# A Mamba-2 block, cross-attention and experts on one core: the decay differences formed on VectorE and GpSimd instead of TensorE, and a regular step per tile

## The chip, the cores and the metric

One core of a Trainium2 chip runs the whole program. The metric is device time in microseconds (us), the median of several executions. TensorE multiplies matrices into PSUM, VectorE, ScalarE and GpSimd compute elementwise, and SyncE issues the DMA transfers. Each engine has its own instruction stream and runs it in order; semaphores written by hand in the program tie the streams together.

## The reference, cut to what matters

A decoder layer: a state-space (Mamba-2) block with 128 heads of 64 channels in 8 groups, then cross-attention, then three experts. The change is in the state-space block alone. With T = 512 tokens in chunks of 128, this is what a head computes:

```python
A_cs = jnp.cumsum(Ac, axis=-1)
L = jnp.exp(segsum(Ac))
M = jnp.einsum('bcihn,bcjhn->bcijh', Ch, Bh) * jnp.transpose(L, (0, 2, 3, 4, 1))
Y_diag = jnp.einsum('bcijh,bcjhp->bcihp', M, hc)
...
y = (Y_diag + Y_off).reshape(b, S, H_M, P_M)[:, :s] + D_res
yg = y * jax.nn.silu(gate)
ygr = ygr * jax.lax.rsqrt(jnp.mean(ygr * ygr, axis=-1, keepdims=True) + EPS)
out = jnp.einsum('bsd,od->bso', y, out_proj_w)
```

`L[i, j]` is exp(A_cs[i] - A_cs[j]) for j <= i in a chunk and 0 above the diagonal. Its exponent is the decay difference.

## The kernel before

The block loops over 8 groups (16 heads each) and in a group over 8 tiles of two heads, 128 channels (`U = 8`, index `u`). The weights are split into a high and a low part, so a projection of one tile (`project`, L751) is twelve matmuls of 128x512: three products for each of four slices. A group has 18 projections, `n` = 0 for B, 1 for C, 2 + 2u for the tile's hidden channels (hid) and 3 + 2u for its gate. They use two PSUM banks, even `n` in `proj_ps0`, odd `n` in `proj_ps1`, and the split weights stand in rings of three (`WR`).

What a tile needs, in order:

- ScalarE takes hid out of PSUM (`tap_hid`, L397), VectorE adds the other three taps of the convolution (`conv_hid`, L583, three dependent instructions), ScalarE applies silu (`silu_hid`, L411).
- TensorE transposes hid (`transposes`, L796), VectorE scales it to tokens (`to_tokens`, L602, writes `hc`), GpSimd makes the decayed copy `hcd` (`decay`, L313, two instructions) and the matrix `off_mat` (`off_matrix`, L306).
- The mixing matrix of a head, `m_mat[:, h]`: exp of the decay differences (ScalarE, `exps`, L445) times the masked product of B and C (`mix_head`, L610, VectorE).
- TensorE's `within` (L812, L817) sums the tile's y in `y_ps`; VectorE adds the skip term (`within`, L617, writes `y_tmp`).
- GpSimd multiplies by the gate (`gated_y`, L321), ScalarE rounds the result to its high part (`high_y`, L435), GpSimd forms the low part (`low_y`, L326), and TensorE's `out_proj` (L829, twelve matmuls) adds the tile to the group's output in the four banks `out_ps`.
- For the norm ScalarE squares y (`square`, L440) and GpSimd adds the squares up (`add_sq`, L333). When the group's eight tiles are in, TensorE sums over channels (`sums`, L840), GpSimd takes the power (L351), and VectorE adds the four output banks into `x_acc` (L687).
- For each projection ScalarE makes the high part of the weights (`split_hi`, L391) and VectorE the low part (`split_lo`, L573); for the output weights of a tile `scale_wo` (L428) and `low_wo` (L623) do this.

Before the change the decay differences come from TensorE: `difs` (L775, L783) writes a mask of large negative numbers into the four `out_ps` banks and adds rows in three bf16 parts of A_cs and -A_cs, four heads at a time, so four times in a group. It stands at the head of each group, among the first tiles' projections, because the banks are free only between two groups' outputs. The parts are made once in a prologue (L551 to L556), kept in DRAM and loaded for each group (`load_dif`). `exps` reads the banks.

The order on every engine is the order in which its `group` function calls these helpers. SyncE's `group` issues the loads in a fixed order too, each behind its semaphore wait. `order` in the program is thus the only schedule there is.

## Time and profile before

| | us |
|---|---|
| median of three executions | 1199.63 (1198.67 to 1204.43) |
| the profiled execution | 1207.69 |
| its span in the trace | 1205.9 |
| prologue, to the first product of B and C | 60.4 |
| eight groups | 60.4 to 882.8, 103.0 each |
| attention and experts | from 885 on, 321 |

The profiled execution took 0.7% more than the median. The span is the trace from the first to the last instruction; 1.8 us of the execution lie around it. In one group of 103.0 us TensorE is busy 99.0 us, VectorE 68.2, GpSimd 57.4 and ScalarE 51.9, at a mean granted clock of TensorE of 0.98. The view by stretches of time gives such numbers for each group, the timeline the instructions in order with the wait ahead of each and what ended it, and the view by line the shortest, the median and the longest duration of an instruction over the run. A matmul's row lasts longer than the distance to the next row's start, since matmuls overlap; distances are taken from start to start.

### The profile page before, as it was taken

What the parts mean: (1) busy time and instruction counts of PE and PEld (TensorE: products, weight loads), DVE (VectorE), ACT (ScalarE), POOL (GpSimd) and SP (SyncE); (2) the same over time, 40 slices, a digit from 0 to 9 for tenths busy, and PEclk for the clock granted to TensorE, in tenths of its full rate; (3) what the DMA queues carried; (4) which work ended last, traced back from release to release, by engine and by line L of the source; (5) the groups of instructions that cost most, each with busy time, mean ns of one, the idle gap of its engine ahead of it and who ended that gap; (6) DMA issues with size and microseconds to landing.
All of it is one profiled execution on the core that took longest, in us unless ns stands there. A gap on an engine that the chain in (4) does not pass through costs nothing. (4 is left out here: it accounts for less than half of the span.)

```text
span 1205.9 us, 19654 instructions
## 1 busy us (share of the span) xinstructions
PE 1077.8 (89%) x6462; PEld 739.8 (61%) x6478; DVE 735.4 (61%) x1109; ACT 522.1 (43%) x844; POOL 476.3 (39%) x452
## 2 busy tenths in 40 slices
PE   3499999999999999999999999999968798887996
PEld 1267767776776777678677677767743233333442
DVE  4756675675666767666666756757545588723323
ACT  1364455446446444644644554454301266640200
POOL 1037636654662674476376366537610000000000
PEclk9699999999999999999999999989979599997998
DMA  4213323322322232233133133513003611000000
GB/s 149 86 45 107 108 61 99 96 91 65 112 82 78 82 113 78 72 100 109 43 103 109 61 99 96 199 64 96 9 24 113 283 41 40 20 1 1 0 1 35
DMA packets 38144, 95.62 MB, mean 79 GB/s; under 512 B 6624, under 2 KB 14048, under 8 KB 37216
## 3 DMA queue, kind: packets, MB, share of 16 engines
q1 hardware_dynamic: 38112, 95.21, 24.3%
q8 instruction: 19, 0.31, 0.1%
q14 instruction: 13, 0.11, 0.0%
HBM read 90.86 MB, written 4.33 MB: 79 GB/s over the span
## 5 line engine op out<-in xcount | busy, mean ns | idle before, releaser
L751 PE MATMUL proj_ps<-h_hi,w_hi 128*128 128x512 f32 x576 | 231.6, 402 | 7.4 <-DVE w_lo L573 6.8
L583 DVE SCALAR_TENSOR_TENSOR conv_acc<-proj_ps,conv_w,conv_acc 128x510 f32<-128x510 f32 (+2 forms) x240 | 178.3, 743 | 79.1 <-ACT conv_acc L397 66.1
L751 PE MATMUL proj_ps<-h_lo,w_hi 128*128 128x512 f32 x576 | 226.5, 393 | 0.0
L751 PE MATMUL proj_ps<-h_hi,w_lo 128*128 128x512 f32 x576 | 226.0, 392 | 0.0
L573 DVE TENSOR_TENSOR w_lo<-w_raw,w_hi 128x512 fp32r<-128x512 f32 x144 | 106.1, 738 | 145.0 <-ACT w_hi L391 145.0
L321 POOL TENSOR_TENSOR y_tmp<-y_tmp,gate 128x512 f32<-128x512 f32 x64 | 97.0, 1516 | 195.8 <-DVE y_tmp L617 195.8
L306 POOL TENSOR_TENSOR off_mat<-off_mat,cb_off 128x512 f32<-128x512 f32 x64 | 96.3, 1505 | 94.3 <-DVE cb_off L644 94.3
L751 PEld LDWEIGHTS proj_ps<-h_hi,w_hi 128*128 128x128 f32 x576 | 109.1, 189 | 33.5 <-issue 9.8
L751 PEld LDWEIGHTS proj_ps<-h_hi,w_lo 128*128 128x128 f32 x576 | 109.0, 189 | 24.1
L751 PEld LDWEIGHTS proj_ps<-h_lo,w_hi 128*128 128x128 f32 x576 | 109.1, 189 | 21.4
L326 POOL TENSOR_TENSOR y_lo<-y_tmp,y_hi 128x512 fp32r<-128x512 f32 x64 | 82.9, 1296 | 75.5 <-ACT y_hi L435 75.5
L829 PE MATMUL out_ps<-wo_hi,y_hi 128*128 128x512 f32 x256 | 111.3, 435 | 0.0
L610 DVE TENSOR_TENSOR m_mat<-m_mat,cb 128x512 f32<-128x512 f32 x128 | 107.7, 846 | 3.7 <-ACT m_mat L445 3.7
L397 ACT ACTIVATE conv_acc<-proj_ps,conv_b,conv_w 128x512 f32<-128x512 f32 x80 | 62.2, 777 | 97.6 <-PE proj_ps L751 97.6
L829 PE MATMUL out_ps<-wo_lo,y_hi 128*128 128x512 f32 x256 | 101.4, 396 | 0.0
L829 PE MATMUL out_ps<-wo_hi,y_lo 128*128 128x512 f32 x256 | 101.2, 395 | 0.0
L1181 DVE TENSOR_REDUCE nmax<-max_ps 128x1 f32<-128x512 f32 x128 | 82.3, 686 | 28.9 <-PE max_ps L1357 27.5
L812 PE MATMUL y_ps<-m_mat,hc 128*64 128x128 f32 x1024 | 88.4, 295 | 12.5 <-POOL hcd L313 12.5
L333 POOL TENSOR_TENSOR sq_sum<-sq_sum,sq 128x512 f32<-128x512 f32 x56 | 92.1, 1645 | 4.5 <-ACT sq L440 4.5
L435 ACT CAST y_hi<-y_tmp 128x512 fp32r<-128x512 f32 x64 | 39.5, 617 | 124.9 <-POOL y_tmp L321 124.9
L411 ACT ACTIVATE hid<-conv_acc 128x512 f32<-128x512 f32 x64 | 40.5, 632 | 122.2 <-DVE conv_acc L583 122.1
L391 ACT CAST w_hi<-w_raw 128x512 fp32r<-128x512 f32 x144 | 87.8, 611 | 2.0 <-DVE lead L564 1.8
(238 smaller groups left out, 1665.4 us busy)
## 6 DMA issues: line engine op xcount, KB each, us to landing
w_raw<-in_w_main SPq DMA_DIRECT2D x72, 512.0 KB, 3.3
wo_raw<-in_w_out SPq DMA_DIRECT2D x32, 512.0 KB, 3.3
off_mat<-exp_acs SPq DMA_DIRECT2D x64, 256.0 KB, 3.4
w<-in_w SPq DMA_DIRECT2D x2, 3072.0 KB, 16.3
q_st<-q_parts_d SPq DMA_DIRECT2D x48, 64.0 KB, 2.2
early_space<-in_ctxT SPq DMA_DIRECT2D x1, 2048.0 KB, 9.1
k_st<-k_parts_d SPq DMA_DIRECT2D x48, 32.0 KB, 1.8
q_parts_d<-q_parts SPq DMA_DIRECT2D x3, 384.0 KB, 3.4
```

Of the source, the lines that this page charges most:

```text
L306: nc.gpsimd.tensor_tensor(off_mat[:, u % 2], off_mat[:, u % 2], cb_off[:].unsqueeze(1).to_broadcast([P, 2, NB, P]), ALU.mult).then_inc(off ...
L321: nc.gpsimd.tensor_tensor(y_tmp[:, u % 2, :], y_tmp[:, u % 2, :], gate[:, u % 2, :], ALU.mult).then_inc(gated, 1)
L326: nc.gpsimd.tensor_tensor(y_lo[:, u % 2, :], y_tmp[:, u % 2, :], y_hi[:, u % 2, :].bitcast(F32), ALU.subtract).then_inc(y_lo_done, 1)
L333: nc.gpsimd.tensor_tensor(sq_sum[:], sq_sum[:], sq[:], ALU.add).then_inc(sq_done, 1)
L391: nc.scalar.copy(w_hi[:, n % WR].rearrange("p k o -> p (k o)"), w_raw[:, j % WR, n % 2].rearrange("p k o -> p (k o)")).then_inc(w_hi_done, 1)
L573: nc.vector.tensor_tensor(w_lo[:, n % WR].rearrange("p k o -> p (k o)"), w_raw[:, n // 2 % WR, n % 2].rearrange("p k o -> p (k o)"), w_hi[ ...
L583: ins = nc.vector.scalar_tensor_tensor(acc[:, :, k:], src[:, :, :SEQ - k], conv_w[:, col, KC - 1 - k], acc[:, :, k:], ALU.mult, ALU.add)
L610: nc.vector.tensor_tensor(m_mat[:, h, :], m_mat[:, h, :], cb[:], ALU.mult).then_inc(m_done, 1)
L751: ins = nc.tensor.matmul(ps[:], w[:, n % WR, k, :], h[:, k, :], start=k == 0 and i == 0, stop=k == KD - 1 and i == 2)
L812: nc.tensor.matmul(y_ps[rows, cols], hc[:, u % 2, c, rows], m_mat[:, 2 * u + hh, cols], start=True, stop=c % 2 == 0)
L829: ins = nc.tensor.matmul(out_ps[t][:], y[:, u % 2, t * P:(t + 1) * P], w[:, u % 2, :], start=u == 0 and i == 0, stop=u == U - 1 and i == 2)
L1181: nc.vector.tensor_reduce(nmax[:, s, t, 2 * m + i:2 * m + i + 1], max_ps[:, i, :], AX.X, ALU.max, negate=True).then_inc(smax_done, 1)
```

## The change

The decay differences are no longer made on TensorE. A_cs goes to DRAM in one piece in fp32 (`acs_rows`), and its transpose is kept in SBUF (`acs_tok`). For each tile SyncE loads the two heads' rows, the same to all 128 partitions, straight into `m_mat` (`load_rows`, 512 KB; 8 a group instead of 8 loads of 12 KB). GpSimd subtracts `acs_tok` from the even head (`even_dif`) and VectorE from the odd head (`odd_dif`). ScalarE takes the magnitude of both heads in one instruction of 128x1024 (`magnitudes`) and then exp of its negative (`exps`, also 128x1024, two tiles in a row at every second step). Above the diagonal the result is finite, and the mask in the product of B and C removes it. The mask tile and the three bf16 parts are gone.

On TensorE `difs` is gone, and a step is now hid and gate of tile u+1, the output projection of tile u-1, the transposes of tile u+1 and y of tile u. B, C, hid and gate of the next group's first tile stand at the end of a group, as do its product of B and C and its first transposes. The other engines' orders follow: VectorE begins a step with the y of tile u-1, the two mixing matrices of tile u and the convolution of tile u+1 (whose three instructions have none between them any more), and ends it with `odd_dif`; GpSimd runs decay, gate, low part, off-diagonal matrix, the sum of squares, `even_dif`; ScalarE begins with `high_y` and does `square` after `silu_hid`. Row loads for the next group's tile u follow y of tile u. The refills of `w_raw`, `wo_raw` and `off_mat` are issued in the new order of steps.

```diff
-            def load_dif(g):
...
+            def load_rows(g, u):
+                sp.dma_start(m_mat[:, 2 * u:2 * u + 2, :],
+                             acs_rows[bass.ds(g * HG + 2 * u, 2)].unsqueeze(0).to_broadcast([P, 2, T])
+                             ).then_inc(row_loaded[u], 16)
...
+            for u in range(4):
+                load_rows(0, u)
             load_e(0, 0)
             load_e(0, 1)
+            for u in range(4, U):
+                load_rows(0, u)
...
+            def refill_tile(g, u, last):
+                sp.wait_ge(y_ready, U * g + u + 1)
+                if not last or u < U - 2:
+                    load_e(g + (u + 2) // U, (u + 2) % U)
+                if not last:
+                    load_rows(g + 1, u)
...
+            def even_dif(g, u):
+                pool.wait_ge(row_loaded[u], 16 * g + 16)
+                row = m_mat[:, 2 * u, :].rearrange("p (c t) -> p c t", c=TT)
+                nc.gpsimd.tensor_tensor(row, row, acs_tok[:, :, bass.ds(g * HG + 2 * u, 1)].to_broadcast([P, TT, P]),
+                                        ALU.subtract).then_inc(dif_even, 1)
...
                 for u in range(U):
-                    if u < U - 1:
-                        off_matrix(u + 1)
-                    gated_y(u)
-                    low_y(u)
-                    if u < U - 1:
-                        decay(u + 1)
-                    add_sq(u)
+                    decay(u)
+                    if u:
+                        gated_y(u - 1)
+                        low_y(u - 1)
+                    off_matrix(u)
+                    if u:
+                        add_sq(u - 1)
+                    if u < U // 2:
+                        even_dif(g, u + U // 2)
+                    elif not last:
+                        even_dif(g + 1, u - U // 2)
+                gated_y(U - 1)
+                low_y(U - 1)
+                add_sq(U - 1)
...
+            for u in range(3):
+                magnitudes(0, u)
+            exps(0, 0)
+            exps(0, 1)
             tap_b(0)
...
             def group(g, last):
+                for u in range(U - 1):
+                    if u:
+                        high_y(g, u - 1)
+                    tap_hid(g, u + 1)
+                    if 2 * u + 7 < HV or not last:
+                        split_hi(g, 2 * u + 7)
+                    scale_wo(g, u)
+                    silu_gate(g, u + 1)
+                    if 2 * u + 8 < HV or not last:
+                        split_hi(g, 2 * u + 8)
+                    silu_hid(g, u + 1)
+                    if u:
+                        square(g, u - 1)
+                    if u < 5:
+                        magnitudes(g, u + 3)
+                    elif not last:
+                        magnitudes(g + 1, u - 5)
+                    if u % 2:
+                        exps(g, u + 1)
+                        exps(g, u + 2)
...
+            def odd_dif(g, u):
+                dve.wait_ge(row_loaded[u], 16 * g + 16)
...
             for first in range(WR):
                 split_lo(0, first)
+            for u in range(U // 2):
+                odd_dif(0, u)
...
+            def group(g, last):
+                for u in range(U - 1):
+                    if u:
+                        within(g, u - 1)
+                    mix_head(g, 2 * u)
+                    mix_head(g, 2 * u + 1)
+                    conv_hid(g, u + 1)
                     if 2 * u + 7 < HV or not last:
                         split_lo(g, 2 * u + 7)
                     if 2 * u + 8 < HV or not last:
                         split_lo(g, 2 * u + 8)
                     low_wo(g, u)
+                    to_tokens(g, u + 1)
+                    if u < U // 2:
+                        odd_dif(g, u + U // 2)
+                    elif not last:
+                        odd_dif(g + 1, u - U // 2)
+                within(g, U - 2)
...
                 if not last:
                     conv_bc(g + 1, 1)
                     split_lo(g, HV + 4)
+                    odd_dif(g + 1, U // 2 - 1)
+                within(g, U - 1)
+                if not last:
+                    conv_hid(g + 1, 0)
...
             def group(g, last):
...
+                for u in range(U - 1):
                     project(g, hid_half(u + 1))
+                    project(g, gate_half(u + 1))
+                    if u:
+                        out_proj(g, u - 1)
+                    transposes(g, u + 1)
                     within(g, u)
-                    out_proj(g, u - 1, (0, 1))
-                    project(g, gate_half(u + 1))
-                    transposes(g, u + 1)
-                    out_proj(g, u - 1, (2, 3))
                 if not last:
                     project(g + 1, 0)
+                    project(g + 1, 1)
+                out_proj(g, U - 2)
                 within(g, U - 1)
...
                 if not last:
                     project(g + 1, hid_half(0))
+                    project(g + 1, gate_half(0))
                 sums(g)
-                out_proj(g, U - 1, range(TT))
+                out_proj(g, U - 1)
+                if not last:
+                    cbs(g + 1)
+                    transposes(g + 1, 0)
```

How the streams stand at the three places that the prediction speaks of; names in brackets are the semaphores that a row waits for, and rows that only hold a wait or set a register are kept.

GpSimd, a step in the middle of a group, before: the matrix `off_mat` for the next tile, then the tile's gate, low part, the next tile's decay and the sum of squares.

```order
L306 TENSOR_TENSOR off_mat<-off_mat,cb_off 128x512 [waits e_loaded1]
L320 REGISTER_ALU [waits within_done]
L321 TENSOR_TENSOR y_tmp<-y_tmp,gate 128x512 [waits gate_done]
L326 TENSOR_TENSOR y_lo<-y_tmp,y_hi 128x512 [waits y_hi_done]
L313 ISA [waits hc_done]
L313 TENSOR_TENSOR hcd<-hc,dec_tok 128x2x64
L313 ISA
L313 TENSOR_TENSOR hcd<-hc,dec_tok 128x2x64
L333 TENSOR_TENSOR sq_sum<-sq_sum,sq 128x512 [waits sq_done,squared]
```

GpSimd, the same step in the changed kernel, from the decay of tile u on.

```order
L302 ISA [waits hc_done]
L302 TENSOR_TENSOR hcd<-hc,dec_tok 128x2x64
L302 ISA
L302 TENSOR_TENSOR hcd<-hc,dec_tok 128x2x64
L310 TENSOR_TENSOR y_tmp<-y_tmp,gate 128x512 [waits gate_done,within_done]
L315 TENSOR_TENSOR y_lo<-y_tmp,y_hi 128x512 [waits y_hi_done]
L295 TENSOR_TENSOR off_mat<-off_mat,cb_off 128x512 [waits e_loaded1]
L322 TENSOR_TENSOR sq_sum<-sq_sum,sq 128x512 [waits sq_done,squared]
L283 ISA [waits row_loaded7]
L283 TENSOR_TENSOR m_mat<-m_mat,acs_tok 128x512
```

`off_mat` moved behind the low part, the decay ahead of the gate, and a subtraction of 128x512 into `m_mat` stands between the sum of squares and the next decay.

ScalarE, before, from silu of hid to the second weight split of a step: the high part of y, silu of the gate and the square follow each other.

```order
L411 ACTIVATE hid<-conv_acc 128x512 [waits conv_done]
L435 CAST y_hi<-y_tmp 128x512 [waits out_step,gated]
L420 REGISTER_ALU
L421 ACTIVATE gate<-proj_ps 128x512 [waits proj_ready]
L440 ACTIVATE sq<-y_tmp 128x512 [waits sq_done,gated]
L389 ISA
L391 CAST w_hi<-w_raw 128x512 [waits proj_ready,w_loaded0]
```

ScalarE, the changed kernel, a step with even u from silu of the gate on to the high part of y in the step after it.

```order
L416 ACT_TABLE_LOAD
L416 ACTIVATE gate<-proj_ps 128x512 [waits proj_ready]
L384 ISA
L386 CAST w_hi<-w_raw 128x512 [waits proj_ready,w_loaded0]
L405 REGISTER_ALU
L406 ACTIVATE hid<-conv_acc 128x512 [waits conv_done]
L435 ACTIVATE sq<-y_tmp 128x512 [waits sq_done,gated]
L438 REGISTER_ALU
L440 ACTIVATE m_mat<-m_mat 128x1024 [waits dif_odd,dif_even]
L430 CAST y_hi<-y_tmp 128x512 [waits out_step,gated]
```

The square now stands behind both silus and a weight split, and the high part of y opens the next step. In steps with even u a table load stands ahead of silu of the gate, since the step before ended in exp.

TensorE, before, the third quarter of `difs` ahead of the first y of a group.

```order
L772 REGISTER_ALU
L775 MATMUL out_ps<-above,ident_b 128x512
L783 MATMUL out_ps<-dif_r,dif_l 128x128 x16
L801 REGISTER_ALU
L804 ISA
L812 MATMUL y_ps<-m_mat,hc 64x128 x4
L817 MATMUL y_ps<-off_mat,hcd 64x128 x2
```

TensorE, the changed kernel, the end of a step: the last matmul of the output projection of tile u-1, the transposes of tile u+1, then y of tile u.

```order
L834 MATMUL out_ps<-wo_hi,y_lo 128x512
L799 REGISTER_ALU
L802 MATMUL tr_ps<-ident,hid 128x128 x4
L811 REGISTER_ALU
L818 MATMUL y_ps<-m_mat,hc 64x128 x4
L823 MATMUL y_ps<-off_mat,hcd 64x128 x2
```

The mask and difference matmuls are gone, and y of a tile stands directly behind transposes.

## Rows read from the trace of the kernel before

**Rows 1.** windows view, two stretches; columns: stretch, length, busy (count) per engine, clock, DMA

```profile
370.00:473.00 103.00, 99.04 (x639) 77.44 (x640) 68.20 (x97) 51.94 (x89) 57.44 (x49) 0.98 0.28 88
...
782.00:885.00 103.00, 91.79 (x578) 69.76 (x578) 60.73 (x84) 44.22 (x75) 54.57 (x49) 0.93 0.17 57
```

**Rows 2.** timeline of TensorE in the difs, fourth group: start, length, ..., idle before

```profile
376.11 1.86 PE L775 MATMUL out_ps<-above,ident_b 128*128 128x512 bf16 x4
...
378.23 0.50 PE L751 MATMUL proj_ps<-h_hi,w_hi 128*128 128x512 f32 x1
...
381.95 1.58 PE L775 MATMUL out_ps<-above,ident_b 128*128 128x512 bf16 x3 [2.07 <-ACT m_mat L445]
...
384.01 1.12 PE L812 MATMUL y_ps<-m_mat,hc 128*64 128x128 f32 x8
...
386.47 1.04 PE L775 MATMUL out_ps<-above,ident_b 128*128 128x512 bf16 x4
...
387.77 0.50 PE L751 MATMUL proj_ps<-h_hi,w_hi 128*128 128x512 f32 x1
```

**Rows 3.** timeline of TensorE: first matmul of hid 3, 4, 5 and of the next B

```profile
401.53 0.48 PE L751 MATMUL proj_ps<-h_hi,w_hi 128*128 128x512 f32 x1
...
412.63 0.40 PE L751 MATMUL proj_ps<-h_hi,w_hi 128*128 128x512 f32 x1
...
423.02 0.39 PE L751 MATMUL proj_ps<-h_hi,w_hi 128*128 128x512 f32 x1
...
455.00 0.40 PE L751 MATMUL proj_ps<-h_hi,w_hi 128*128 128x512 f32 x1
```

**Rows 4.** timeline of ScalarE in one step

```profile
411.75 0.62 ACT L435 CAST y_hi<-y_tmp 128x512 fp32r<-128x512 f32 x1 [2.37 <-POOL y_tmp L321]
...
412.28 0.59 ACT L421 ACTIVATE gate<-proj_ps 128x512 f32<-128x512 f32 x1
...
412.77 0.62 ACT L440 ACTIVATE sq<-y_tmp 128x512 f32<-128x512 f32 x1
...
415.72 0.78 ACT L397 ACTIVATE conv_acc<-proj_ps,conv_b,conv_w 128x512 f32<-128x512 f32 x1 [1.82 <-PE proj_ps L751]
...
416.40 0.61 ACT L391 CAST w_hi<-w_raw 128x512 fp32r<-128x512 f32 x1
...
416.91 0.72 ACT L428 ACTIVATE wo_hi<-wo_raw,gnorm 128x512 fp32r<-128x512 f32 x1
```

**Rows 5.** source view: minimum/median/maximum ns over the run

```profile
L333 POOL TENSOR_TENSOR sq_sum<-sq_sum,sq x56: 1262/1720/1733, 96.9 to 875.1; 128x512 f32<-128x512 f32 x56
...
L610 DVE TENSOR_TENSOR m_mat<-m_mat,cb x128: 678/704/1747, 67.8 to 863.4; 128x512 f32<-128x512 f32 x128
...
L623 DVE SCALAR_TENSOR_TENSOR wo_lo<-wo_raw,gnorm,wo_hi x64: 739/886/1760, 69.3 to 871.2; 128x512 fp32r<-128x512 f32 x64
...
L583 DVE SCALAR_TENSOR_TENSOR conv_acc<-proj_ps,conv_w,conv_acc x240: 731/744/751, 53.6 to 862.7; 128x510 f32<-128x510 f32 x40, 128x506 f32<-128x506 f32 x40, 128x508 f32<-128x508 f32 x40
```

**Rows 6.** timelines of GpSimd and VectorE at the head of the fifth group

```profile
479.53 1.72 POOL L306 TENSOR_TENSOR off_mat<-off_mat,cb_off 128x512 f32<-128x512 f32 x1
...
480.04 1.75 DVE L623 SCALAR_TENSOR_TENSOR wo_lo<-wo_raw,gnorm,wo_hi 128x512 fp32r<-128x512 f32 x1
```

**Rows 7.** lines view of ScalarE: busy, mean ns of one, idle before

```profile
L1106 ACT ACTIVATE probs<-sc_ps 128x1024 f32<-128x1024 f32 x64 | 65.5, 1025 | 49.6 <-PE sc_ps L1379 48.1
...
L445 ACT ACT_TABLE_LOAD x8 | 10.3, 1283 | 0.1
```

**Rows 8.** timelines of ScalarE and SyncE in the prologue; page, DMA issues

```profile
52.69 0.78 ACT L397 ACTIVATE conv_acc<-proj_ps,conv_b,conv_w 128x512 f32<-128x512 f32 x1 [6.27 <-PE proj_ps L751]
...
48.29 0.33 SPq L211 DMA_DIRECT2D dif_l<-acs_neg  x1
...
w<-in_w SPq DMA_DIRECT2D x2, 3072.0 KB, 16.3
```

**Rows 9.** timeline of TensorE before the last group's sums

```profile
876.50 1.02 PE L840 MATMUL tr_ps<-ones,sq_sum 128*128 128x1 f32 x8 [2.99 <-POOL sq_sum L333]
```

More of the change, by code:

```diff
@@ L38 @@
 WR = 3
-BIG = 1e38
 def decoder_program(nc, A):
@@ L455, in _ @@
             tap_hid(0, 0)
+            split_hi(0, 5)
             silu_bc(0, 1)
[L457 removed]
+            silu_gate(0, 0)
+            silu_hid(0, 0)
+            split_hi(0, 6)
             def group(g, last):
[L460 to L475 removed]
+                for u in range(U - 1):
+                    if u:
+                        high_y(g, u - 1)
                     tap_hid(g, u + 1)
@@ L635, in _, with pair_terms @@
             split_lo(0, 5)
-            def group(g, last):
+            split_lo(0, 6)
+            def pair_terms(g):
                 dve.wait_ge(cb_ready, 2 * g + 1)
@@ L725, in _ @@
             ins.then_inc(pe_step, 1)
+            pe.wait_ge(vec_step, V["acs"])
+            for c in range(TT):
+                ins = nc.tensor.transpose(out_ps[0][:, c * P:(c + 1) * P], acs[:, c * P:(c + 1) * P], ident[:])
+            ins.then_inc(pe_step, 1)
             pe.wait_ge(act_step, 9)
@@ L832, in out_proj @@
                         ins.then_inc(out_ready, 1)
-                if u < U - 1 and TT - 1 in ts:
+                if u < U - 1:
                     ins.then_inc(out_step, 1)
```

245 lines of the change are left out of this document (77 added, 168 removed).

## The prediction

> **What bounds the kernel now.** I read the busy time by stretches first, then TensorE's timeline through a group, then the other engines' timelines beside it. Seven groups last 103 us each and TensorE is busy in 99 us of them [rows 1], so TensorE sets the pace of the eight groups and every removed matmul should count. The part behind 885 us is untouched.
>
> In a group two stretches differ. The tiles' steps are nearly free of waits: hid of tile 4 to hid of tile 5 takes 10.4 us, and the five steps from 401.5 to 455.0 take 10.7 us on average [rows 3]. The head of a group is where time is lost: the second quarter of the differences runs from 376.1 to 378.2, the third from 379.9 (its wait of 2.07 us for exp included) to 384.0, the fourth from 386.5 to 387.8 [rows 2]. With 1.1 us for the first, estimated from the shorter of the others, that is 8.6 us a group. The group's y at 384.0 takes 2.5 us; 1.0 us of it is the clock, which falls for part of this stretch, since the mean of the group is 0.98 [rows 1, 2].
>
> **What the change takes away.** 8.6 us of matmuls and their wait, 1.0 us of the lower clock and some 1.6 us of small waits in five steps (10.7 against 10.4 each [rows 3]). TensorE alone would then need about 103.0 - 8.6 - 1.0 - 1.6 = 92 us a group. For TensorE the order inside a step costs nothing: a step holds the same 36 wide matmuls, transposes and y, so 10.4 us.
>
> **What it adds, and where.** Per tile VectorE gets a subtraction of 128x512 and GpSimd another; ScalarE gets two instructions of 128x1024 for two of 128x512, and four pairs of table loads a group for one. No row shows the subtractions. The nearest have the same shape: 0.68 us on VectorE alone, 1.26 on GpSimd alone, and up to 1.75 and 1.73 when both engines want SBUF [rows 5]. A 1024 wide exp takes 1.03 us, a table load 1.28 [rows 7]. The sums would fit: per step VectorE needs some 8 us, GpSimd 8, ScalarE 8, all under 10.4. So the question is not busy time but the turn, the chain that leads from one tile's instruction back to the same one of the next tile.
>
> **The turn.** In the new order GpSimd may gate tile u only behind decay, `even_dif` and `add_sq` of the step; `add_sq` waits for the square, and ScalarE reaches the square only behind `high_y` of that same tile, tap, two splits, `scale_wo` and both silus. So gate to gate is one closed chain through ScalarE, VectorE and GpSimd. From the start of `high_y`, by distances of starts [rows 4]:
>
> - `high_y` 0.53, then the tap, which ends 0.78 after its start: 1.31.
> - The convolution: three dependent instructions at 0.74 [rows 5], with hops 2.6 us: 3.9. (ScalarE's own line of two splits, `scale_wo` and silu of the gate ends earlier, at 3.3.)
> - silu of hid 0.53, the square 0.62 and a hop: `add_sq` can start at 5.15.
> - GpSimd alone: `add_sq` 1.25, `even_dif` 1.25, decay 0.8, gate 1.27 and hops: 9.7 us to the next `high_y`.
>
> With even u ScalarE loads the silu table ahead of the gate; its own line then ends at 4.6 instead of 3.3 and the turn is 10.4. Without anything else TensorE's 10.4 us would remain the pace.
>
> But GpSimd's part runs beside VectorE's `low_wo`, `odd_dif` and the two mixing matrices. At the head of the fifth group GpSimd's 128x512 starts at 479.53 and VectorE's `low_wo` at 480.04, and both last 1.7 us instead of 1.26 and 0.74: VectorE's ends 0.54 us after GpSimd's, so one waits for the other to finish [rows 5, 6]. The Trainium skill (SBUF — State Buffer, "SBUF: two separate sides") says the same against this change: the port pair that both engines share is an exclusive lock, the loser blocks for the whole instruction, and a VectorE instruction with two SBUF inputs takes it. By that rule every collision counts in full; if the port were shared by halves, the turn would be near 10.4.
>
> The convolution reads PSUM and never lasts over 0.75 us [rows 5], so it doesn't collide. Between the square and the next `high_y` stand 0.6 us left of `low_wo` and three instructions of about 0.54 us on the port: 2.2 us. The turn is then 9.7 + 2.1 = 11.8 us with odd u, and about 12.1 with even u (`low_wo` is through earlier there). Bounds: 9.7 to 10.4 without collisions, so 10.4 by TensorE; 12.5 if every GpSimd instruction is also as long as the 1.73 of the row. I take 11.8 and 12.1, since in the present kernel the median of `add_sq` is already 1.72 [rows 5].
>
> The Trainium skill (ScalarE: Activation LUTs, "What ACT_TABLE_LOAD costs") gives 2.66 us for a switch of tables, its drain included. No drain shows in the rows here; by the page the even turn would be 1.4 us longer and the total some 40 us higher.
>
> **The group.** Counted from hid of tile 1: hid and gate 5.5 us, then silu of the gate, a split and silu of hid 1.7 (there is no output projection to cover them), transposes 0.5, y 1.5, VectorE's `within` 0.8, the gate 1.3: the first `high_y` starts at 11.4. Six turns, 3 x 11.8 + 3 x 12.1, make 71.7. From the last of these on VectorE's line sets the end: C's tap ends 3.1 us later, C's convolution waits for B's and ends at 8.7, then split, `odd_dif` and `within` of tile 7 to 10.5, gate, `high_y`, `low_y` and `add_sq` to 15.1, where TensorE, idle for 3 us, takes the sums; sums and the last output projection to 18.7, the last addition into `x_acc`, a split, the masked product and `cb_off` to 21.9, transposes to 22.3. Together 105.4 us. A gap of 3 us ahead of the sums brought the lower clock in the last group now (matmuls after the wait of 2.99 us; mean clock 0.93 [rows 1, 9]); at half speed the last output projection costs 1.2 us more, so 106 us against 103.0: **+3.0 us a group**, 21 us for seven. The last group has no next one to prepare and ends about 2 us later.
>
> **The prologue.** Now the differences are needed only after the group has started; then three tiles' rows must be loaded, subtracted, made positive and two tiles go through exp before ScalarE takes B out of PSUM (at 52.7 now [rows 8]), and VectorE waits for four tiles before its first convolution. The first load from scratch starts at 48.3 now [rows 8]; without the six bf16 parts about 45. Three loads are 1.5 MB; 3 MB took 16.3 us [rows 8], so 8 us: 53. `even_dif` 1.3, magnitude 1.0, table 1.3, two exps 2.1 and hops: 59.3. **+6.6 us**, between 3 (loads at 3.3 us each side by side) and 10.
>
> Row loads of later groups are issued four steps ahead, some 45 us, and cost nothing; if SyncE's queue were held up that long, both subtractions would wait and the turn with them. The refills stand in step order behind waits that come before the data is due by a step or more.
>
> Sum: 21 + 2 + 6.6 = +30 us on the profiled 1207.7, so 1238; the median stands 8 us lower, so **1230**.
>
> **Rivals.**
> - *TensorE keeps the pace* (faster). If GpSimd and VectorE meet less than I count, the steps take 10.4 us and a group 11.4 + 6 x 10.4 + 22.3 = 96, with one drop of the clock 97: -6 x 7, -4 in the last group, +6.6: 1160. For it: the engines' sums fit and TensorE loses 10 us of work a group. Against it: `add_sq` at 1.72. It decides when the turn is under 11.3 us, for 0.1 us of turn is 0.6 us of group, 4.8 us in all.
> - *The clock* (slower still). TensorE would stand idle 1.5 us in each step, ahead of the output projection. The wait of 2.07 us in the differences went with the lower clock, smaller waits in the steps did not [rows 1, 2]. If half the steps lost 1.7 us by it, 6 us a group come on top: 1275.
> - *No change*: a turn of 11.2 to 11.4 and a short prologue: within 6 us of 1200.
> - A group at 92 us with all waits hidden would give about 1118; the tail's chain speaks against it.
>
> **How the numbers follow.** Forecast (1205 to 1255) 0.58, TensorE's pace 0.22 (0.02 of it near 1118), the clock 0.12, no change 0.08. A difference under 0.5%, 6 us, can't be told from none. Slower 0.70 (forecast and clock), same 0.08, faster 0.22. The range 1160 to 1265 leaves out the lower half of the second case and most of the third. The forecast's own range is 1205 to 1255.
>
> **What would show it.** Right: groups of about 106 us, GpSimd's gate to gate at 11.8 to 12.1 us, `add_sq` and `even_dif` near 1.7 us, TensorE waiting some 1.5 us a step for `low_y` ahead of the output projection and 3 us ahead of the sums, B's tap near 59 us. Wrong: steps of 10.4 us with no wait on TensorE, or GpSimd's instructions at 1.3; then the collisions were overcounted. Wrong too: TensorE waiting for weights or rows, which I count at nothing.

## The result, and the profile after

The changed kernel takes 1232.85 us (median of four runs, 1228.93 to 1235.34) beside 1201.14 us of the kernel before on the same chip: ratio 1.026, 95% interval 1.022 to 1.030. The forecast was 1230. The profiled execution took 1231.66 us, its span is 1229.9.

The stretches first, a whole group and the last one, in the windows view of the changed kernel (the columns are those of [rows 1]):

```profile
381.21:486.75 105.54, 95.04 (x557) 74.76 (x557) 74.64 (x104) 66.22 (x95) 67.82 (x57) 0.98 0.38 124
804.20:903.30 99.10, 84.52 (x512) 68.06 (x512) 65.78 (x87) 53.49 (x78) 59.51 (x53) 0.96 0.22 78
```

A group takes 105.5 us (forecast 106) where it took 103.0 [rows 1], although TensorE is busy 4 us less in it. No engine is full: what a group lasts must be a chain. What TensorE waits for, in the view of the waits over the whole run (total, times, longest):

```profile
PE out_ps L834 <- POOL y_lo L315: 31.1, 45, 4.7
PE tr_ps L845 <- POOL sq_sum L322: 26.7, 8, 5.5
PE tr_ps L802 <- ACT hid L406: 21.6, 31, 1.8
```

It waits for GpSimd ahead of 45 of the 64 output projections, and ahead of every `sums`. The chain itself is read from two timelines, GpSimd's and ScalarE's, over one step with odd u and one with even u. GpSimd:

```profile
430.53 1.73 POOL L322 TENSOR_TENSOR sq_sum<-sq_sum,sq 128x512 f32<-128x512 f32 x1 [2.01 <-ACT sq L435]
432.23 1.50 POOL L283 TENSOR_TENSOR m_mat<-m_mat,acs_tok 128x512 f32<-128x512 f32 x1
433.69 1.21 POOL L302 TENSOR_TENSOR hcd<-hc,dec_tok 128x128 f32<-128x128 f32 x2
434.87 1.73 POOL L310 TENSOR_TENSOR y_tmp<-y_tmp,gate 128x512 f32<-128x512 f32 x1
...
442.60 1.41 POOL L322 TENSOR_TENSOR sq_sum<-sq_sum,sq 128x512 f32<-128x512 f32 x1 [2.75 <-ACT sq L435]
443.96 1.50 POOL L283 TENSOR_TENSOR m_mat<-m_mat,acs_tok 128x512 f32<-128x512 f32 x1
445.43 1.65 POOL L302 TENSOR_TENSOR hcd<-hc,dec_tok 128x128 f32<-128x128 f32 x2
447.04 1.28 POOL L310 TENSOR_TENSOR y_tmp<-y_tmp,gate 128x512 f32<-128x512 f32 x1
```

ScalarE, `high_y` of three tiles:

```profile
425.28 0.62 ACT L430 CAST y_hi<-y_tmp 128x512 fp32r<-128x512 f32 x1 [4.89 <-POOL y_tmp L310]
...
436.63 0.62 ACT L430 CAST y_hi<-y_tmp 128x512 fp32r<-128x512 f32 x1 [1.90 <-POOL y_tmp L310]
...
448.36 0.62 ACT L430 CAST y_hi<-y_tmp 128x512 fp32r<-128x512 f32 x1 [4.89 <-POOL y_tmp L310]
```

ScalarE waits for the gate, GpSimd waits for the square, each in turn: a closed chain. From `high_y` to `add_sq` it is 5.25 us (odd) and 5.97 (even), from there through `even_dif`, decay and gate to the next `high_y` 6.10 and 5.76: 11.35 and 11.73, mean 11.54, and TensorE's steps have the same mean.

### The profile page after: what moved, and what is told of

Its sections match the earlier page's. It is cut to its first block and busy times, and to the rows that moved or that the text cites. A ratio compares the mean times of both kernels' runs of the same rounds, so it can differ in the third digit from the quotient of the medians.

```text
span 1229.9 us, 18625 instructions
## 1 busy us (share of the span) xinstructions
PE 1051.3 (85%) x5842; PEld 728.0 (59%) x5842; DVE 790.2 (64%) x1168; ACT 635.0 (52%) x890; POOL 556.2 (45%) x514
## 5 line engine op out<-in xcount | busy, mean ns | idle before, releaser
L776 PE MATMUL proj_ps<-h_hi,w_hi 128*128 128x512 f32 x576 | 235.9, 410 | 7.7 <-DVE w_lo L579 4.5
L302 POOL TENSOR_TENSOR hcd<-hc,dec_tok 128x128 f32<-128x128 f32 x128 | 87.0, 698 | 105.0 <-DVE hc L608 105.0
L322 POOL TENSOR_TENSOR sq_sum<-sq_sum,sq 128x512 f32<-128x512 f32 x56 | 82.9, 1481 | 103.0 <-ACT sq L435 103.0
L616 DVE TENSOR_TENSOR m_mat<-m_mat,cb 128x512 f32<-128x512 f32 x128 | 113.8, 928 | 5.3 <-ACT m_mat L445 5.0
L310 POOL TENSOR_TENSOR y_tmp<-y_tmp,gate 128x512 f32<-128x512 f32 x64 | 96.7, 1510 | 32.9 <-DVE y_tmp L623 32.1
L283 POOL TENSOR_TENSOR m_mat<-m_mat,acs_tok 128x512 f32<-128x512 f32 x64 | 92.4, 1444 | 36.7 <-DMA m_mat<-acs_rows 36.6
L834 PE MATMUL out_ps<-wo_hi,y_lo 128*128 128x512 f32 x256 | 106.3, 415 | 0.0
L834 PE MATMUL out_ps<-wo_lo,y_hi 128*128 128x512 f32 x256 | 105.7, 413 | 0.0
L579 DVE TENSOR_TENSOR w_lo<-w_raw,w_hi 128x512 fp32r<-128x512 f32 x144 | 96.0, 684 | 8.3 <-ACT w_hi L386 8.2
L1099 ACT ACTIVATE probs<-sc_ps 128x1024 f32<-128x1024 f32 x64 | 65.4, 1023 | 48.3 <-PE sc_ps L1372 46.7
```

The lines of the kernel that those rows point to most:

```text
L283: nc.gpsimd.tensor_tensor(row, row, acs_tok[:, :, bass.ds(g * HG + 2 * u, 1)].to_broadcast([P, TT, P]), ALU.subtract).then_inc(dif_even, 1)
L302: ins = nc.gpsimd.tensor_tensor(hcd[:, u % 2, :, hh * HD:(hh + 1) * HD], hc[:, u % 2, 0:TT:2, hh * HD:(hh + 1) * HD], dec_tok[:, :, bass.d ...
L310: nc.gpsimd.tensor_tensor(y_tmp[:, u % 2, :], y_tmp[:, u % 2, :], gate[:, u % 2, :], ALU.mult).then_inc(gated, 1)
L322: nc.gpsimd.tensor_tensor(sq_sum[:], sq_sum[:], sq[:], ALU.add).then_inc(sq_done, 1)
L579: nc.vector.tensor_tensor(w_lo[:, n % WR].rearrange("p k o -> p (k o)"), w_raw[:, n // 2 % WR, n % 2].rearrange("p k o -> p (k o)"), w_hi[ ...
L616: nc.vector.tensor_tensor(m_mat[:, h, :], m_mat[:, h, :], cb[:], ALU.mult).then_inc(m_done, 1)
```

## The experiments

Each kernel was timed beside the kernel before on the same chip. "Step" is the distance from gate to gate on GpSimd inside a group, its two values where they alternate, "group" the distance from one `rstd_g` of GpSimd (the power taken once a group) to the next; both are differences of starts in the traces, and "group" leaves out the last one, which is shorter. The rows come from several chips, on which the kernel before took 1201 to 1206 us, so that small differences are better read from the ratios (in brackets a 95% interval).

| kernel | us | ratio to before | step | group |
|---|---|---|---|---|
| before | 1201 to 1206 | 1 | 9.98, 11.21 | 102.5 |
| changed | 1232.85 | 1.026 [1.022, 1.030] | 10.90, 12.18 | 105.5 to 106.0 |
| e1: `even_dif` ahead of `add_sq` | 1185.38 | 0.986 [0.984, 0.989] | 10.38, 10.75 | 98.5 to 99.5 |
| e2: square behind `high_y` | 1196.33 | 0.993 [0.991, 0.996] | 10.87 | 99.9 to 101.6 |
| e3: order of before | 1251.62 | 1.040 [1.038, 1.042] | 13.34, 11.7 | 108 to 109 |
| e4: e1 and e2 | 1228.68 | 1.021 [1.018, 1.024] | 11.55 | 103 to 106 |
| e5: e1, tail and head | 1160.40 | 0.960 [0.956, 0.965] | 10.38, 10.75 | 96.4 |
| e6: e4, `to_tokens` early | 1257.34 | 1.043 [1.039, 1.046] | 11.38, 12.10 | 109.3 |
| e7: 4 of 512 columns of `odd_dif` | 1206.75 | 1.000 [0.997, 1.003] | 10.44, 11.30 | 102.4 |
| e8: e1 and tail | 1169.40 | 0.969 [0.966, 0.973] | 10.37, 10.75 | 96.7 to 99.5 |
| e9: e4, VectorE late | 1229.25 | 1.020 [1.017, 1.024] | 10.77, 12.08 | 105.9 |
| e10: e5, VectorE late | 1199.05 | 0.994 [0.992, 0.995] | 10.77, 12.08 | 102.5 |
| e11: changed, VectorE late | 1241.65 | 1.030 [1.028, 1.032] | 10.09, 12.97 | 107 |
| e12: e4, 4 of 512 columns of `even_dif` | 1177.56 | 0.977 [0.975, 0.979] | 10.33, 10.82 | 98.7 |

**e1, is it the turn?** The theory: the closed chain through ScalarE, VectorE and GpSimd. The rival: the load of the engines, collisions or the clock.

```diff
                     off_matrix(u)
-                    if u:
-                        add_sq(u - 1)
                     if u < U // 2:
                         even_dif(g, u + U // 2)
                     elif not last:
                         even_dif(g + 1, u - U // 2)
+                    if u:
+                        add_sq(u - 1)
```

> Two lines of GpSimd's step are exchanged: even_dif stands ahead of add_sq, everything else as in the changed kernel. Theory of the turn: GpSimd waited 2.0 to 2.75 us for the square ahead of add_sq; even_dif (1.50 us) now fills that wait and leaves the chain from gate to gate, which falls from 11.35 (odd) and 11.9 (even) to about 10.0 to 10.4 us. TensorE's 10.4 us set the step again: six steps by 1.1 us are 6.6 us a group, some 50 us in all, about 1180. Rival (load): if it is the sum of the work on GpSimd and VectorE, the collisions at the port or TensorE's clock that set the step, the same instructions on the same engines cost the same: 1226 to 1240. In between if collisions only move to other partners: 1195 to 1215.

1185.38. GpSimd does the same work, one pair of neighbours exchanged, and 47 us are gone; the steps last 10.56 us on average, 0.2 us more than TensorE's own (10.33 in the changed kernel's step behind tile 0, which has no wait). Its timeline for the step that answers to the second one above:

```profile
435.61 1.06 POOL L283 TENSOR_TENSOR m_mat<-m_mat,acs_tok 128x512 f32<-128x512 f32 x1
438.37 1.40 POOL L322 TENSOR_TENSOR sq_sum<-sq_sum,sq 128x512 f32<-128x512 f32 x1 [1.70 <-ACT sq L435]
439.74 1.21 POOL L302 TENSOR_TENSOR hcd<-hc,dec_tok 128x128 f32<-128x128 f32 x2
441.06 1.67 POOL L310 TENSOR_TENSOR y_tmp<-y_tmp,gate 128x512 f32<-128x512 f32 x1
```

`even_dif` now fills the wait for the square and takes 1.06 us instead of 1.50, since VectorE is in the convolution then. The rival of the load falls: where one instruction stood made the changed kernel slower than the one before.

**e2 and e4, the other way out of the same turn.** The square moves up, alone and with e1.

```diff
                     if u:
                         high_y(g, u - 1)
+                        square(g, u - 1)
                     tap_hid(g, u + 1)
...
                     silu_hid(g, u + 1)
-                    if u:
-                        square(g, u - 1)
```

> ScalarE squares tile u-1 right behind high_y of tile u-1 in the steps, ahead of the tap (in the changed kernel behind silu of hid). Theory of the turn: add_sq no longer waits for the convolution; what is left of the chain, high_y, square, tap, convolution, silu of hid, transposes, hc, decay, gate, is about 8.5 to 9.2 us, so TensorE's 10.4 us set the step: about 1180, like the exchange on GpSimd. Rival (ScalarE and the convolution set the step, not GpSimd's queue): tap and convolution start 0.53 us later in each step, some +25 us: 1255. Rival (load): no change, 1226 to 1240.

> Both moves at once: square right behind high_y, and even_dif ahead of add_sq. Theory of the turn: if one move already takes the chain under TensorE's 10.4 us, the second adds nothing: within 6 us of the faster of the two, 1175 to 1185. If one move alone leaves the turn above 10.4 (collisions), the two together are faster than either. Rival (load): 1226 to 1240.

e2 gains 37 us, not the 50 expected; e4 is back at 1228.68, the number of the load rival, which e1 had refuted. GpSimd waits for `hc` now, not for the square. e4's VectorE, and its GpSimd behind that:

```profile
427.39 2.53 DVE L588 SCALAR_TENSOR_TENSOR conv_acc<-proj_ps,conv_w,conv_acc 128x510 f32<-128x510 f32 x3 [3.17 <-ACT conv_acc L392]
429.83 2.22 DVE L578 TENSOR_TENSOR w_lo<-w_raw,w_hi 128x512 fp32r<-128x512 f32 x2
431.97 0.74 DVE L628 SCALAR_TENSOR_TENSOR wo_lo<-wo_raw,gnorm,wo_hi 128x512 fp32r<-128x512 f32 x1
432.64 0.68 DVE L607 TENSOR_TENSOR hc<-tr_ps,dt_tok 128x512 f32<-128x512 f32 x1
433.24 0.68 DVE L635 TENSOR_TENSOR m_mat<-m_mat,acs_tok 128x512 f32<-128x512 f32 x1
433.84 0.74 DVE L622 SCALAR_TENSOR_TENSOR y_tmp<-hid,d_skip,y_ps 128x512 f32<-128x512 f32 x1
434.50 1.28 DVE L615 TENSOR_TENSOR m_mat<-m_mat,cb 128x512 f32<-128x512 f32 x2
```

```profile
429.61 1.29 POOL L322 TENSOR_TENSOR sq_sum<-sq_sum,sq 128x512 f32<-128x512 f32 x1
433.48 1.06 POOL L302 TENSOR_TENSOR hcd<-hc,dec_tok 128x128 f32<-128x128 f32 x2 [2.58 <-DVE hc L607]
434.65 2.27 POOL L310 TENSOR_TENSOR y_tmp<-y_tmp,gate 128x512 f32<-128x512 f32 x1
```

By these rows there is a second closed chain behind the first: `high_y`, square, tap, convolution, and then VectorE's whole queue, two splits, `low_wo`, `to_tokens`, `odd_dif`, `within`, before the gate may run. Freed from its wait, GpSimd does `add_sq` just when the splits come: the two take 2.22 us instead of 1.28. And the gate takes 2.27 us: VectorE began its two mixing matrices 0.15 us earlier, and the gate ends 1.14 us behind the second.

**e6 and e9, shortening the second chain by moving VectorE's work.** e6 moves `to_tokens` ahead of the second split; e9 moves `odd_dif` and the `low_wo` of the tile before to where VectorE waits for the tap.

```diff
                     if 2 * u + 7 < HV or not last:
                         split_lo(g, 2 * u + 7)
+                    to_tokens(g, u + 1)
                     if 2 * u + 8 < HV or not last:
                         split_lo(g, 2 * u + 8)
                     low_wo(g, u)
-                    to_tokens(g, u + 1)
```

> On top of both moves (1228.7, 11.54 us a step): VectorE does to_tokens ahead of the second split and of low_wo. Theory (a second turn: with the square's wait gone, high_y, square, tap, convolution, silu, transposes, to_tokens behind two splits and low_wo, decay, gate close the chain, and the splits now collide with even_dif and add_sq, 2.2 us for two): to_tokens starts 1.3 to 1.8 us earlier, the turn falls to about 10, the steps to TensorE's 10.4: 1175 to 1190. Rival (GpSimd's gate, now 2.28 us beside VectorE's row of odd_dif, within and mix, is what is lost): to_tokens gains nothing, 1215 to 1230.

```diff
                     mix_head(g, 2 * u + 1)
+                    if u < U // 2:
+                        odd_dif(g, u + U // 2)
+                    elif not last:
+                        odd_dif(g + 1, u - U // 2)
+                    if u:
+                        low_wo(g, u - 1)
                     conv_hid(g, u + 1)
...
-                    low_wo(g, u)
                     to_tokens(g, u + 1)
-                    if u < U // 2:
-                        odd_dif(g, u + U // 2)
-                    elif not last:
-                        odd_dif(g + 1, u - U // 2)
...
                 mix_head(g, HG - 1)
+                low_wo(g, U - 2)
```

> On top of both moves (1228.7, 11.55 us from gate to gate): on VectorE low_wo of tile u-1 and odd_dif stand behind the two mixing matrices, ahead of the next convolution, where VectorE waits 3.2 us for the tap; before, they stood between the convolution and within. Theory (second turn through VectorE's queue: the gate waits for within, and within for convolution, two splits, low_wo, to_tokens, odd_dif): 1.4 us leave that chain, the turn falls to 10.1 to 10.4, steps at TensorE's pace: 1170 to 1190. Rival (what is lost is the port, and the work only meets other partners): 1215 to 1240.

> The changed kernel with only low_wo and odd_dif moved behind the mixing matrices: the same instructions at another place, so that VectorE does not use the port while GpSimd is on add_sq, even_dif, decay and gate. Port theory: these get 0.6 to 1.0 us faster in the turn of 11.54, 4 to 6 us a group: 1190 to 1205. Rival (GpSimd's times are its own, or the mixing matrices alone make the collision): 1222 to 1236.

None of the three gains what the theory gave, and e6 and e11 are slower than either side had it. In e6 decay does start earlier, but the gate then waits 1.28 us for `within`, which now stands behind a split, `low_wo` and `odd_dif`. In e9 the moved pair meets GpSimd's `low_y` and `off_matrix` (VectorE's timeline, then GpSimd's):

```profile
433.45 1.78 DVE L635 TENSOR_TENSOR m_mat<-m_mat,acs_tok 128x512 f32<-128x512 f32 x1
435.15 1.76 DVE L628 SCALAR_TENSOR_TENSOR wo_lo<-wo_raw,gnorm,wo_hi 128x512 fp32r<-128x512 f32 x1
436.84 2.52 DVE L588 SCALAR_TENSOR_TENSOR conv_acc<-proj_ps,conv_w,conv_acc 128x510 f32<-128x510 f32 x3
```

```profile
433.11 1.57 POOL L315 TENSOR_TENSOR y_lo<-y_tmp,y_hi 128x512 fp32r<-128x512 f32 x1 [0.73 <-ACT y_hi L430]
434.64 1.73 POOL L295 TENSOR_TENSOR off_mat<-off_mat,cb_off 128x512 f32<-128x512 f32 x1
```

They run strictly one at a time: `low_y` ends at 434.68, `odd_dif` 0.55 us later, `off_matrix` 1.14 behind that, `low_wo` 0.54 behind that. Two instructions of VectorE that take 0.7 us alone take 3.4, and the convolution starts at 436.84 where its tap (433.47, 0.76 us) had long ended. TensorE waits for `wo_lo` as well, 25.8 us in all. e11 is the same move in the changed kernel. GpSimd's four instructions do get faster, as the theory had it (from `add_sq` to the gate 3.42 and 3.09 us instead of 4.34 and 4.44), but in every second step the wait for the square grows to 4.26 us. So one step falls to 10.09 us, the other rises to 12.97, and their mean of 11.53 is that of the changed kernel. e11 is 9 us slower because a group has one long step more than short ones and a longer last one (12.53 us instead of 12.07). For e9 the rival, that work on the port only meets other partners, is what happened; for e6 and e11 neither side had it.

**e7 and e12, taking port work away instead of moving it.** e7 leaves out 508 of the 512 columns of `odd_dif` in the changed kernel, e12 the same of `even_dif` in e4; the edit of e7:

```diff
-                nc.vector.tensor_tensor(row, row,
-                                        acs_tok[:, :, bass.ds(g * HG + 2 * u + 1, 1)].to_broadcast([P, TT, P]),
+                nc.vector.tensor_tensor(row[:, :, 0:1], row[:, :, 0:1],
+                                        acs_tok[:, :, bass.ds(g * HG + 2 * u + 1, 1)],
                                         ALU.subtract).then_inc(dif_odd, 1)
```

> The changed kernel with odd_dif cut to 4 of its 512 columns (the odd heads' decay matrix is taken of rows that are mostly not subtracted). It measures the collisions: odd_dif stands on no chain of the turn, so with the port theory only even_dif, decay and gate beside it get faster, 0.3 to 0.6 us of a turn of 11.54, 2 to 4 us a group: 1200 to 1218. Rival (GpSimd's instructions take 1.5 to 1.7 us for another reason than VectorE's traffic): no change, 1228 to 1236.

> On top of both moves (1228.7, 11.55 us from gate to gate) even_dif is cut to 4 of its 512 columns (the even heads' decay matrix is taken of rows that are mostly not subtracted). In that order nothing waits for even_dif in the step: add_sq behind it is needed only at the group's end, and GpSimd then waits 2.58 us for hc. Theory (port: VectorE's splits, behind the convolution on the chain to the gate, wait for even_dif and add_sq to end, 2.21 us for two instead of 1.28): add_sq ends 1 us earlier, ahead of the splits, which fall to about 1.3 to 1.5; steps of 10.7 to 10.9, 30 to 40 us less: 1190 to 1200. Rival (VectorE's chain is long by itself, GpSimd's idle work costs nothing): 1224 to 1234.

e7: 1206.75, inside what the port theory gave. GpSimd's instructions became faster by VectorE's leaving: `even_dif` 1.10 us on average instead of 1.44, one decay instruction 0.53 instead of 0.70 (lines view of GpSimd, e7; mean ns stand behind the busy time). The gate became slower, 1.65 instead of 1.51 us, so part of the collisions moved on:

```profile
L283 POOL TENSOR_TENSOR m_mat<-m_mat,acs_tok 128x512 f32<-128x512 f32 x64 | 70.1, 1096 | 38.1 <-DMA m_mat<-acs_rows 38.1
L302 POOL TENSOR_TENSOR hcd<-hc,dec_tok 128x128 f32<-128x128 f32 x128 | 65.0, 528 | 110.0 <-DVE hc L608 110.0
```

e12: 1177.56, 51 us less than e4 for 1 us of GpSimd's work a step that no instruction of the step waits for. The two splits of a step, 2.22 us in e4, are down to 0.79 and 0.69 us, in every second step to 1.40 for both (VectorE, then GpSimd's gate):

```profile
413.35 0.79 DVE L578 TENSOR_TENSOR w_lo<-w_raw,w_hi 128x512 fp32r<-128x512 f32 x1
414.34 0.69 DVE L578 TENSOR_TENSOR w_lo<-w_raw,w_hi 128x512 fp32r<-128x512 f32 x1 [0.20 <-ACT w_hi L386]
424.10 1.40 DVE L578 TENSOR_TENSOR w_lo<-w_raw,w_hi 128x512 fp32r<-128x512 f32 x2
```

```profile
428.30 1.75 POOL L310 TENSOR_TENSOR y_tmp<-y_tmp,gate 128x512 f32<-128x512 f32 x1 [0.31 <-DVE y_tmp L622]
```

A step of 10.58 us on average has lost most of its excess over TensorE's 10.33. The expected 30 to 40 us were too few: the gate fell too, from 2.27 to between 1.67 and 1.79 us. By estimate that is 0.5 to 0.6 of the 0.97 us of a step (see the end of the next section), and no run shows that it follows from `even_dif`. The rival (1224 to 1234) falls.

**e3, one part of the change alone.** The differences off TensorE, all else in the order of before. The magnitudes and exps had no place there; I put them at the end of ScalarE's step, exps at even u. TensorE's part of the edit in a step; the other engines' orders go back likewise:

```diff
-                    project(g, hid_half(u + 1))
-                    project(g, gate_half(u + 1))
-                    if u:
-                        out_proj(g, u - 1)
-                    transposes(g, u + 1)
-                    within(g, u)
+                    project(g, hid_half(u + 1))
+                    within(g, u)
+                    out_proj(g, u - 1, (0, 1))
+                    project(g, gate_half(u + 1))
+                    transposes(g, u + 1)
+                    out_proj(g, u - 1, (2, 3))
```

> One part of the change alone: the differences are off TensorE as in the changed kernel (row loads, even_dif, odd_dif, magnitudes and exps by tile), but TensorE, ScalarE, VectorE and GpSimd keep the order of the kernel before (y right behind hid, output projection in halves, C, gate of tile 0 and the masked products where they were). Theory of the turn: there the square follows high_y within two instructions, and add_sq and even_dif stand behind decay, so no closed chain is as long as TensorE's step; a group is 103.0 less 8.6 less 1.0 less 1 to 2 us, 91 to 94, eight groups some 70 us less, prologue +4: 1130 to 1145. Rival (the subtractions cost it, not the order: collisions of GpSimd and VectorE, table loads): as slow as the changed kernel or nearly, 1200 to 1235.

1251.62, over 100 us beside the theory's number and above the rival's. TensorE waits for `hcd` ahead of y (waits view):

```profile
PE y_ps L821 <- POOL hcd L302: 70.1, 54, 2.2
```

ScalarE and VectorE say why; ScalarE's exps stand ahead of the next tap, and the convolution ahead of VectorE's `within`:

```profile
435.17 2.01 ACT L444 ACTIVATE m_mat<-m_mat 128x1024 f32<-128x1024 f32 x2
437.08 0.76 ACT L391 ACTIVATE conv_acc<-proj_ps,conv_b,conv_w 128x512 f32<-128x512 f32 x1
```

```profile
441.41 0.74 DVE L626 SCALAR_TENSOR_TENSOR y_tmp<-hid,d_skip,y_ps 128x512 f32<-128x512 f32 x1
```

```profile
442.32 1.59 POOL L310 TENSOR_TENSOR y_tmp<-y_tmp,gate 128x512 f32<-128x512 f32 x1 [4.00 <-DVE y_tmp L626]
```

The gate follows at 442.32, after a wait of 4.00 us, and `hcd` of the next tile stands behind it. So in that order, with this place for the exps, another turn closes. Given the differences on GpSimd and VectorE the new order is 19 us better than this old one, and with two lines exchanged 66. Whether the old order with another place for the exps would beat it was not tried.

**e8 and e5, what a group loses beside its steps.**

```diff
-                out_proj(g, U - 2)
                 within(g, U - 1)
+                out_proj(g, U - 2)
...
                 low_wo(g, U - 1)
+                within(g, U - 1)
                 if not last:
                     conv_bc(g + 1, 1)
                     split_lo(g, HV + 4)
                     odd_dif(g + 1, U // 2 - 1)
-                within(g, U - 1)
-                if not last:
                     conv_hid(g + 1, 0)
```

> On top of the exchange on GpSimd (1185.4) only the tail's move: y and within of tile 7 ahead of output projection 6 and of C's convolution. If the wait ahead of the sums (1.8 us a group, 5.5 in the last) is set by within standing behind C's convolution: 15 to 25 us less, 1160 to 1170. Rival (C's convolution, now later, delays hid 0's and the wait moves to cb_off): 1180 to 1190.

e5 has in addition `project(g + 1, hid_half(1))` between `cbs` and the first transposes, `within` ahead of `transposes` in step 0, and the last `split_lo` behind `pair_terms`.

> On top of the exchange on GpSimd (1185.4): y and VectorE's within of tile 7 stand ahead of output projection 6 and C's convolution; hid of tile 1 of the next group is projected ahead of the first transposes; in step 0 y stands ahead of the transposes; the last split of a group moves behind cb_off. If the waits left on TensorE are what a group still loses (sums 1.8, cb_off 2.1, hid of step 0 1.8: 5.7 us a group), all go: some 40 us less, 1145. Rival (the tail is one chain, sums to mean square to pow to x_acc to the masked product, and the wait only moves on to the next instruction): within 10 us of 1185.

1169.40 and 1160.40; e8 as expected, e5 15 us above it. The wait ahead of `sums`, 17.8 us over e1's run, is 1.1 in e8, while that for `cb_off` grows from 11.7 to 16.6, a part of what the rival said. e5's group in the windows view:

```profile
350.00:446.40 96.40, 91.67 (x558) 73.89 (x557) 80.00 (x104) 66.53 (x95) 64.08 (x57) 1.00 0.42 136
```

The granted clock is 1.00, where the changed kernel has 0.98. Of the 4.7 us that TensorE isn't busy, 1.5 each go to y of tile 0 (for `off_matrix`) and to output projection 0. This is the fastest kernel measured, 4% under the kernel before, with all of the change's edits in it.

> On top of the exchange with the tail and head moves (1160.4, groups of 96.4 us at full clock, steps of 10.56): low_wo and odd_dif behind the mixing matrices, and off_matrix of tile 0 ahead of decay of tile 0, since y of tile 0 waited 1.5 us for it. If the second turn through VectorE still sets the steps (10.38 and 10.75 in turn): 0.2 us by six steps, 1.5 for y and part of the 1.5 ahead of output projection 0 go, 3 to 4 us a group: 1130 to 1140. Rival (TensorE already sets the steps, low_wo comes too late for the output projection): 1150 to 1165.

e10, e5 with e9's move and `off_matrix` of tile 0 ahead of its decay, is back at 1199.05, outside both expectations; its steps are those of e9, and TensorE waits 23.1 us for `wo_lo`.

## Why the prediction came out

**The turn.** Right, and shown by e1: the same instructions, one pair exchanged, and the steps come within 0.2 us of TensorE's own. Part by part it was 5.25 and 5.97 us to `add_sq` where I had 5.15 and, by the later ScalarE line, 5.85; then 6.10 and 5.76 where I had 4.55 and, for collisions, 2.1 and 1.7.

**The collisions.** The mechanism was right, the size a little off, and two errors met. Alone, `even_dif` takes 1.05 us, not the 1.25 that I took from GpSimd's other instructions of that shape, and by the shortest distances in these runs (`add_sq` 1.23, `even_dif` 1.00, decay 0.72 and gate 1.29 from start to start) the four are 4.2 us; collisions then add 1.9 and 1.5, not 2.1 and 1.7. So 11.35 and 11.73 instead of 11.8 and 12.1. Rows of the changed kernel for `add_sq` and `even_dif` over the run, beside [rows 5] (minimum, median, maximum ns):

```profile
L322 POOL TENSOR_TENSOR sq_sum<-sq_sum,sq x56: 1257/1405/1737, 101.8 to 901.2; 128x512 f32<-128x512 f32 x56
L283 POOL TENSOR_TENSOR m_mat<-m_mat,acs_tok x64: 1042/1498/1753, 46.7 to 853.8; 128x512 f32<-128x512 f32 x64
```

By the median neither is near 1.7 as announced; `add_sq` takes 1.73 in steps with odd u alone. The Trainium skill (SBUF — State Buffer, "SBUF: two separate sides") has the port as a lock that one instruction holds whole; the four instructions of e9 above, each done in the 0.55 or 1.14 us behind the end of the one before, agree.

**The group.** Hid of tile 1 to the first `high_y` 12.35 us (389.76 to 402.11; forecast 11.4), six turns 69.3 (71.7), from there to hid of tile 1 again 23.7 (22.3 and 1.2 of clock): 105.4 against 106.6. The output projection behind the wait of 3.04 us does fall to half speed (1.2 of 2.4 GHz), as counted: the mean granted clock from 489.50 to 493.00 is 0.60. On TensorE's timeline the second row is before the fall, the third after it; from start to start it is 0.23 us there and 0.43 here:

```profile
486.75 1.05 PE L845 MATMUL tr_ps<-ones,sq_sum 128*128 128x1 f32 x8 [3.04 <-POOL sq_sum L322]
...
488.21 0.40 PE L834 MATMUL out_ps<-wo_hi,y_lo 128*128 128x512 f32 x1
...
489.75 0.63 PE L834 MATMUL out_ps<-wo_lo,y_hi 128*128 128x512 f32 x1
```

**The clock as a rival** did not come: waits of 0.6 to 0.8 us in each step left it at 0.98 for the group, as before.

**TensorE's wait in a step** is there, but I had 1.5 us ahead of the output projection; the rows show 0.24 to 0.78. From start to start, hid and gate up to the output projection take 6.4 to 6.5 us where 5.6 without a wait, and in every second step 0.5 more go ahead of the transposes: together, over two steps, nearly the 1.2 us a step by which 11.54 exceeds 10.33.

**The prologue** is the step that failed, though its sum held. B's tap starts at 54.46, not at 59.3: the row loads were issued at 42.70 instead of 45, three tiles had landed 7.1 us later instead of 8, magnitudes ran tile by tile beside the subtractions, and no table load stood between them and exp. But the first `sums` start at 169.07 against 159.66, 9.4 us late, where 6.6 and 3.0 were forecast. B's tap is 1.8 us late instead of 6.6, and from there to the `sums` the changed kernel takes 7.6 us more than the one before, not 3.0. TensorE waits 3.27 us ahead of hid of tile 0, 2.03 for `cb_off` and 1.80 for hid of tile 1; the account of the group has the last (1.7), the first stands nowhere (ScalarE's tap, then TensorE):

```profile
54.46 0.76 ACT L392 ACTIVATE conv_acc<-proj_ps,conv_b,conv_w 128x512 f32<-128x512 f32 x1
```

```profile
57.78 0.47 PE L776 MATMUL proj_ps<-h_hi,w_hi 128*128 128x512 f32 x1 [3.27 <-DVE conv_acc L589]
```

**The last group** got 2.6 us shorter than before by the distance of `rstd_g` (99.1 and 101.7), not 2 longer; no next group is prepared in it, so that its last four steps have no subtractions. Gate to gate falls there from 10.75 and 12.12 us to 10.25 to 10.70, against 10.89 and 12.18 in the other groups. Other work for the next group is gone there too, so the subtractions' part alone is not shown.

**The sum** is closer than its terms. The spans of the two profiled executions differ by 24.0 us, where 29.6 were added up: 10.3 to the first `rstd_g` (forecast 9.6), 19.2 in the next six groups (18), -2.6 in the last (+2), -2.9 behind it (0). The medians differ by 31.7 us, because the profiled execution of the kernel before took 6.5 us more than its median and that of the changed kernel 1.2 less. That these errors nearly cancel, and 1230 lies 3 us beside 1232.85, is luck; that the steps got slower, and by what, is not.

**The rival of TensorE's pace** lost by 0.2 us of turn: the changed kernel's mean of 11.54 lies just above the 11.3 from which it decides. e1 shows that it needed no more than another neighbour.

**Table loads.** ScalarE's even step is 0.72 us longer to `add_sq` than the odd one; the load shows 1.28 us (431.42 in the changed kernel) and the next exp begins 0.02 us behind its end. By the Trainium skill (ScalarE: Activation LUTs, "What ACT_TABLE_LOAD costs") a drain of 1.38 us would come on top; no run here shows it.

**What stays open.** e2 and e4 differ only in the order of `even_dif` and `add_sq`, 10.87 against 11.55 us a step. In e4 the gate mostly waits for both mixing matrices (2.27 us), in e2 for the first alone (1.68), and the second waits for the gate. e4 itself shows both, in one group:

```profile
517.28 1.67 POOL L310 TENSOR_TENSOR y_tmp<-y_tmp,gate 128x512 f32<-128x512 f32 x1
528.24 2.28 POOL L310 TENSOR_TENSOR y_tmp<-y_tmp,gate 128x512 f32<-128x512 f32 x1
```

From tile 1 to tile 6 of a group, e4's 30 steps behind a gate of 2.27 us last 11.53 to 11.57 us, the five behind one of 1.67 outside the last group 10.95 to 10.97. So the outcome at the port is worth 0.6 us of a step, nearly the whole difference of e2 and e4; with 36 long gates in e4's run that makes, by estimate, 22 of the 43 us between e1 and e4. What decides it, with the first mixing matrix 0.15 to 0.16 us ahead of the gate either way, no run tells. And a kernel without e5's two waits of 1.5 us was tried only together with e9's move, which spoiled it.

## What to carry to other kernels

When work leaves the engine that sets the pace, look for the closed chain through the in-order queues that now sets it: start to start of the same instruction, and every engine in between. An instruction that nobody waits for belongs where its engine waits anyway, and exchanging two neighbours can be worth more than the change itself (47 us here against 32). In these runs GpSimd and VectorE had to be counted as one engine for instructions with two operands in SBUF: moving such work shifted the collision to another partner (e9, e10, e11), taking it away shortened the step (e7 by 0.67 us, e12 by 0.97).

## What the runs showed of the hardware

- The loser at the port can be either engine: VectorE's 0.7 us became 1.78 beside one GpSimd instruction (e9), GpSimd's gate 2.27 instead of 1.26 beside two VectorE instructions in a row (e4). One kernel can show either outcome at the same place: in e4 the gate takes 2.27 us in most steps and 1.67 in others.
- VectorE's instructions of a step with an operand in PSUM never lengthened: over e4's run, the one with the most collisions on the gate, `to_tokens` is at 0.675 to 0.693 us and `within` at 0.730 to 0.748; in no run do they or the convolution's take over 0.752.
- A GpSimd subtraction whose second operand is repeated along a row takes 1.05 us alone for 128x512, one with two full operands 1.26.
